# One core's attention and mixture-of-experts kernel: batch 7's positions, tile 1's gate and pair 2's copies take other places in their engines' programs

## The chip, the cores and the metric

One core of one Trainium2 chip runs the whole program. The metric is the device time of one execution in microseconds, lower is better. The kernel before takes 133.32 us in the median of three runs (133.18 to 133.36). All three edits only reorder hand-written instruction streams; one of them also leaves four instructions out whose results nobody reads.

## The reference, cut to what matters

Eight batches of 128 tokens of width 128. An attention block is followed by a reaction-diffusion step, and that by a mixture of eight experts, of which each token takes two:

```python
x = x + attention(condition(x, category))
du = zX * second_difference_along_d(x) + zY * second_difference_along_tokens(x) + zR * x * (1 - x)
logits = du @ Wg                                 # 8 experts
top_vals, top_idx = top_k(logits, 2); probs = softmax(top_vals)
for e in range(8):
    u, v = du @ W1[e], du @ W2[e]
    out += ((u * sigmoid(u) * v) @ W3[e]) * weights[..., e]
return x + out
```

## The kernel before, in words

Five engines run five programs written out by hand, each in its own order; they meet only at semaphores. An engine that waits holds up everything behind that wait in its own program.

**Attention.** The sixteen half batches (`STEPS = 16`) pass in turn through `scores`, `exps`, `transpose_probs_half`, `copy_probsT_half` and `weigh_values`. What follows runs by units: unit u = 0, 1, 2 is a pair of batches, unit 3 is batch 6 and unit 4 is batch 7 (`UNIT`). "Pair 2" is unit 2, batches 4 and 5.

**From attention to routing.** Per unit: the inverse sums are spread by ScalarE (`spread_inverses`), transposed by TensorE (`transpose_inverses`), copied back by ScalarE (`copy_invT`), and VectorE multiplies the attention output by them (`norm_y`). Then come the output projection, the first residual, the update `du` (`diffuse_along`, `diffuse`), the expert scores and `rank_experts`, which writes `chosen_b`. TensorE turns `chosen_b` into positions within each expert's region (`positions`: eleven small products for unit 4), VectorE turns those into row numbers (`find_places`, line 1090 for the count, lines 1093 to 1098 for the places). ScalarE doubles `du` (`repeat_du`, line 802) and writes the gates (`tanh_gap`, `carry_gates`, lines 853 and 860). When places, doubled `du` and gates of a unit are there, GpSimd sends the unit's rows to the sorted array in DRAM with one indirect DMA per batch and choice (`send_tokens`, line 705). Once all sixteen sends have landed, the DMA queue of SyncE loads tile 8 and the seven after it (line 493).

**The expert tiles.** 25 tiles of 128 sorted rows; tiles 0 to 7 hold rows of batches 0 to 3 alone, so they can start before batch 7 is routed. In step t of TensorE's loop: the up products of tile t (`expert_up`, lines 1641 to 1645), the down product of tile t-2 (`expert_down`, line 1666), the transpose of the hidden tile t-1 (`turn_hidden`, line 1657), now and then the transpose of coming input tiles (`turn_x`, line 1611). Expert numbers are loaded into TensorE's sequencer by `load_expert` (line 1621). ScalarE: tanh of tile t (line 879), the weighing of tile t-2's output (`weigh_tile`, line 891), the copy of the transposed hidden tile t-1 (line 886). VectorE: `silu(t)` (line 1206), then `gate_hidden(t)` (line 1213), which writes the hidden tile that `turn_hidden(t)` transposes. GpSimd sends each finished tile back with an indirect DMA (`return_tile`, line 712). SyncE then loads the lines per token, VectorE adds them to the residual, and the result is stored.

In step 2 of TensorE's loop stand, after the down product of tile 0, `positions(4)` and four transposes of the identity (`keep_busy(4, x_bank)`, line 1688). In step 1 of VectorE's loop `find_places(4)` stands between `silu(1)` and `gate_hidden(1)`.

Of the kernel before, what the change touches and what calls it, by code (L numbers as in the profile page):

```python
# [5 lines left out]
def adaln_attention_reaction_moe(  # L6
# [77 lines left out]
    with ctx:  # L84
# [273 lines left out]
        x_lo = sem("x_lo")  # L358
# [21 lines left out]
        x_bank = ps_s[0][:, 512:1024]  # L380
# [370 lines left out]
        def _(act):  # L751
# [34 lines left out]
            def copy_probsT_half(n, i):  # L786
                act.wait_ge(pT_done, 2 * n + 1 + i)
                act.wait_ge(av_done, n - 1)
                nc.scalar.activation(probsT[:, n % 2, QC * i:QC * i + QC, :],
                                     ps_t[:, 512 * i:512 * i + 512].rearrange("j (c i) -> j c i", c=QC), ACT.Copy)\  # L790
                    .then_inc(pT_cp[i], 1)
# [7 lines left out]
            def repeat_du(u):  # L799

                act.wait_ge(du_done, u + 1)
                nc.scalar.activation(pay[:, batches(u), 1, 0:D], pay[:, batches(u), 0, 0:D], ACT.Copy).then_inc(pay_du, 1)
# [31 lines left out]
            def copy_invT(u):  # L834
                act.wait_ge(invT_mm, u + 1)
                if u:

                    act.wait_ge(yT_cp, min(u, 3))
                nc.scalar.activation(invT[:, slots_of(u), :], inv_bank(u).rearrange("h (b i) -> h b i", i=T), ACT.Copy)\
                    .then_inc(pair_cp, 1)  # L840

            def copy_duT(u):
                act.wait_ge(duT_mm, u + 1)
                nc.scalar.activation(duT[:, slots_of(u), :],
                                     choice_bank(u)[:, 0:T * UNIT[u][1]].rearrange("d (b s) -> d b s", s=T), ACT.Copy)\
                    .then_inc(pair_cp, 1)
# [79 lines left out]
                exps(n, QC, 2 * QC)  # L926
            copy_probsT_half(STEPS - 2, 1)
            copy_duT(2)
            copy_probsT_half(STEPS - 1, 0)
            copy_probsT_half(STEPS - 1, 1)  # L930
            spread_inverses(B - 1)
            first_residual(3)
            copy_invT(4)
            tanh_gap(2)
            carry_gates(2)
            repeat_du(2)
            round_x(0)
            round_x(1)
            first_residual(4)
# [32 lines left out]
        def _(dve):  # L972
# [224 lines left out]
            def rest_of_x(g):  # L1197
                n = SIZES[g]
                dve.wait_ge(x_hi, g + 1)
                nc.vector.tensor_tensor(duT_lo[:, g % 2, 0:n, :],  # L1200
                                        turned_x_bank(g)[:, 0:T * n].rearrange("d (n s) -> d n s", n=n),
                                        duT_hi[:, g % 2, 0:n, :].bitcast(F32), ALU.subtract).then_inc(x_lo, 1)
# [6 lines left out]
            def gate_hidden(t):  # L1209
                dve.wait_ge(silu_done, t + 1)  # L1210
                if t >= 2:
                    dve.wait_ge(turned, t - 1)
                nc.vector.tensor_tensor(hidden[:, t % 2, :], silu_u[:, t % 2, :], uv_bank(t)[:, HID:2 * HID], ALU.mult)\  # L1213
                    .then_inc(hid_done, 1)
# [173 lines left out]
            for t in range(1, TILES):  # L1388
                if t == FIRST:
                    rest_of_x(SECOND)  # L1390
                silu(t)
                if t == FIRST:
                    rest_of_x(SECOND + 1)
                if t == 1:
                    find_places(4)
                gate_hidden(t)
                if t == 4:
                    what_is_apart()
                if t == 5:
                    count_more()  # L1400
                if t == 6:
                    tabulate_more()
                if t == 7:
                    tabulate_last()
                if t == TILES - 7:
                    find_tokens()
                if TILES - 6 <= t < TILES - 6 + BACK:
                    mark_tokens(t - TILES + 6)
                if t in (TILES - 4, TILES - 2):
                    add_lines((t - TILES + 4) // 2)  # L1410
                for g in range(3, GROUPS):
                    if g not in (SECOND, SECOND + 1) and t == turn_after(g):
                        rest_of_x(g)
# [4 lines left out]
        def _(pe):  # L1418
# [98 lines left out]
            def transpose_inverses(u):  # L1517
                pe.wait_ge(inv_spread, batches(u).stop)
                if u == 4:

                    pe.wait_ge(exp_done, STEPS)
                else:

                    pe.wait_ge(pT_cp[1], inverse_step(u) - 2)
                for i, b in enumerate(range(batches(u).start, batches(u).stop)):
                    last = nc.tensor.transpose(inv_bank(u)[:, T * i:T * i + T], inv_rep[:, b % 2, :], ident[:, :])
                last.then_inc(invT_mm, 1)
# [87 lines left out]
            def load_expert(t):  # L1615

                if FIRST <= t < FIRST + E:
                    return t - FIRST
                if t in (0, FIRST + E):
                    pe.wait_ge(experts_known, 2 if t else 1)  # L1620
                return pe.value_load(expert_tab[0:1, t:t + 1], min_val=0, max_val=E - 1)
# [167 lines left out]
            end_residual(3)  # L1789
            weigh_values(STEPS - 2)  # L1790
            experts[0] = load_expert(0)
            transpose_inverses(4)
            positions(2)
            weigh_values(STEPS - 1)
            experts[1] = load_expert(1)
            laplace_tokens(3)
# [9 lines left out]
            for t in range(1, TILES + 2):  # L1806
                if t < TILES:
                    if t == FIRST + E:
                        experts[t] = load_expert(t)
                    if t != FIRST:  # L1810
                        expert_up(t, experts[t])
                    if t + 1 < TILES and t + 1 != FIRST + E:
                        experts[t + 1] = load_expert(t + 1)
                if t == FIRST:

                    turn_x(SECOND)
                if t >= 2:
                    expert_down(t - 2, experts[t - 2])
                if t == FIRST:
                    expert_up(t, experts[t])  # L1820
                    turn_x(SECOND + 1)
                if t == 1:
                    transpose_du(4)
                    turn_x(2)
                    positions(3)
                    score_experts(4)
                if t == 2:
                    positions(4)
                    pe.wait_ge(x_lo, 3)
                    keep_busy(4, x_bank)  # L1830
                if t - 1 < TILES:
                    turn_hidden(t - 1)
                if t - 3 >= TILES - BACK:
                    bring_back(t - 3 - TILES + BACK)
                for g in range(3, GROUPS):
                    if g not in (SECOND, SECOND + 1) and t == turn_after(g):
                        turn_x(g)
# [27 lines left out]
```

## Time and profile before

| | |
|---|---|
| Median of three runs | 133.32 us (133.18 to 133.36) |
| The profiled execution | 133.49 us |
| Its span in the trace | 131.7 us, so 1.79 us lie around the span |
| TensorE busy (matmul) | 122.6 us, 93% of the span |
| VectorE busy | 98.9 us, 75% |
| ScalarE busy | 92.3 us, 70% |
| GpSimd busy | 89.1 us, 68% |
| Granted TensorE clock | 1.00 in every slice |

The page of the profile gives such sums. The chain of waits goes back from the last instruction, at each step to what released it. The timeline lists the instructions of an engine in order of time: start in us, duration in us, engine, line, operation, output and inputs, count, and in square brackets the idle time just before and what ended it. Neighbouring instructions of one line are merged, and matmuls overlap, so that the start of the next instruction tells more than an end.

### The profile page before, as it was taken

How to read it: one execution, taken by the hardware profiler on the slowest of the kernel's cores; microseconds unless marked ns; L12 is line 12 of the kernel's file. 1: busy time of each engine (PE TensorE's matmuls, PEld its weight loads, DVE VectorE, ACT ScalarE, POOL GpSimd, SP SyncE). 2: the span in 40 equal slices, each digit the busy share in tenths (PEclk: the TensorE clock that was granted, in tenths of full speed). 3: DMA queues.
4: the chain of work that ended last, by engine and by line, in shares of the span. 5: the costliest groups of instructions: out<-in, count | busy, mean ns of one | idle time of the engine just before them, and what ended most of it. 6: DMA issues, size and time to landing. Idle time of an engine off the chain costs nothing.

```text
span 131.7 us, 3695 instructions
## 1 busy us (share of the span) xinstructions
PE 122.6 (93%) x1063; PEld 86.5 (66%) x1063; DVE 98.9 (75%) x281; ACT 92.3 (70%) x394; POOL 89.1 (68%) x158
## 2 busy tenths in 40 slices
PE   5999999899999999999999899889899999999970
PEld 5978644455665666566557677577678877887960
DVE  4966588988799899797999668576947674889542
ACT  0150999999689899989799676566658785776510
POOL 6989799999986559985693158676654765665000
PEclk9999999999999999999999999999999999999999
DMA  2658989999999900011011221122633321151242
GB/s 53 188 159 231 303 170 307 255 320 303 303 308 303 306 7 0 5 40 40 25 61 43 65 66 61 40 64 61 165 107 86 100 67 38 45 165 43 53 151 80
DMA packets 14270, 17.09 MB, mean 130 GB/s; under 512 B 2085, under 2 KB 12969, under 8 KB 14154
## 3 DMA queue, kind: packets, MB, share of 16 engines
q1 hardware_dynamic: 11321, 14.06, 36.1%
q0 software_dynamic: 1504, 2.24, 6.9%
q10 hardware_dynamic: 1424, 0.56, 1.5%
q8 instruction: 9, 0.15, 0.5%
q14 instruction: 12, 0.09, 0.2%
HBM read 13.31 MB, written 9.85 MB: 176 GB/s over the span
## 4 chain that ended last, share of the span: by engine, by line
PE 59%; POOL 12%; DMA 11%; DVE 7%; issue 7%; ACT 2%; POOLq 0%; DVEq 0%; ACTq 0%; SPq 0%
PE ps_t L1494 12%; PE ps_s L1478 10%; PE ps_m L1512 7%; PE ps_t L1666 6%; DMA coef_rows<-in_condB_zR_dram 6%; POOL y_lines L712 4%; PE ps_s L1641 3%; PE ps_s L1474 3%; PE ps_s L1645 3%; PE ps_s L1642 3%; DMA w_nat<-y_lines 2%; DMA y_lines<-w_nat,x_tiles 2%; PE ps_s L1657 1%; POOL cols_in L551 1%; PE ps_t L1657 1%
## 5 line engine op out<-in xcount | busy, mean ns | idle before, releaser
L829 ACT ACTIVATE probs<-ps_s,neg_max 128x128 f32<-128x128 f32 x128 | 45.5, 407 | 3.3 <-DVE neg_max L975 3.0
L829 ACT ACTIVATION_READ_ACCUMULATOR probs<-ps_s,neg_max 128x1 f32 x128 | 31.7, 248 | 0.0
L712 POOL DMA_INDIRECT y_lines<-w_nat,x_tiles x21 | 20.6, 983 | 13.1 <-issue 7.1
L975 DVE TENSOR_REDUCE neg_max<-ps_s 128x4 f32<-128x512 f32 x32 | 20.8, 682 | 5.3 <-PE ps_s L1478 5.3
L705 POOL DMA_INDIRECT sorted_du<-pay,place_i x16 | 15.8, 986 | 6.4 <-issue 3.5
L1478 PE MATMUL ps_s<-k_slot,qT 32*128 32x512 f32 x64 | 18.0, 640 | 0.0
L1666 PEld LDWEIGHTS ps_t<-w_sb,hiddenT 128*128 128x128 f32 x100 | 13.5, 190 | 6.7 <-issue 5.0
L1494 PE MATMUL ps_t<-ident,probs 128*128 128x128 f32 x128 | 17.8, 279 | 0.0
L1666 PE MATMUL ps_t<-w_sb,hiddenT 128*128 (+1 forms) x100 | 16.7, 290 | 0.9 <-ACT hiddenT L886 0.5
L983 DVE COPY probsT<-ps_t 128x512 f32<-128x512 f32 x25 | 15.9, 665 | 0.7 <-PE ps_t L1494 0.6
L1494 PEld LDWEIGHTS ps_t<-ident,probs 128*128 128x128 f32 x128 | 13.9, 141 | 3.1 <-issue 2.5
L1206 DVE SCALAR_TENSOR_TENSOR cond_w_sb<-cond_w_sb,ps_s 128x256 f32<-128x256 f32 x25 | 10.4, 416 | 7.2 <-ACT cond_w_sb L879 7.1
L879 ACT ACTIVATE cond_w_sb<-ps_s 128x256 f32<-128x256 f32 x25 | 9.6, 382 | 6.5 <-PE ps_s L1645 6.2
L891 ACT ACTIVATE w_nat<-ps_t,x_tiles 128x128 f32<-128x128 f32 x24 | 8.8, 368 | 5.5 <-PE ps_t L1666 4.5
L1641 PE MATMUL ps_s<-w_hi,duT_hi 128*128 (+1 forms) x25 | 12.1, 482 | 0.4 <-ACT duT_hi L871 0.3
L1512 PEld LDWEIGHTS ps_m<-probsT,v_pad 128*32 128x32 f32 x256 | 6.1, 109 | 8.4 <-issue 7.3
L653 POOL TENSOR_TENSOR w_lo<-w_nat,w_hi 128x256 fp32r<-128x256 f32 x16 | 11.2, 729 | 0.2
L1213 DVE TENSOR_TENSOR hidden<-cond_w_sb,ps_s 128x256 f32<-128x256 f32 x25 | 10.5, 420 | 0.8
L1512 PE MATMUL ps_m<-probsT,v_pad 128*32 128x128 f32 x256 | 10.3, 278 | 0.5 <-DVE probsT L983 0.5
L1645 PE MATMUL ps_s<-w_hi,duT_lo 128*128 (+1 forms) x25 | 10.1, 403 | 0.0
L1642 PE MATMUL ps_s<-w_lo,duT_hi 128*128 (+1 forms) x25 | 9.9, 394 | 0.0
L1688 PE MATMUL ps_u<-ident 128*128 128x128 f32 x30 | 6.0, 366 | 1.6 <-POOL ident L543 1.6
(291 smaller groups left out, 255.9 us busy)
## 6 DMA issues: line engine op xcount, KB each, us to landing
sorted_du<-blank_rows SPq DMA_DIRECT2D x1, 5850.0 KB, 21.5
w_nat<-in_L_ffn_W_dram SPq DMA_DIRECT2D x2, 1024.0 KB, 8.7
x_tiles<-sorted_du SPq DMA_DIRECT2D x25, 65.0 KB, 1.9
w_nat<-y_lines SPq DMA_DIRECT2D x4, 256.0 KB, 3.0
x_nat<-in_x_dram SPq DMA_DIRECT2D x2, 256.0 KB, 3.4
y_lines<-x_tiles SPq DMA_DIRECT2D x1, 512.0 KB, 6.5
cond_w_sb<-in_L_cond_W_dram SPq DMA_DIRECT2D x6, 64.0 KB, 2.5
out_dram<-x_nat SPq DMA_DIRECT2D x3, 128.0 KB, 1.8
```

Of the source, the lines that this page charges most:

```text
L705: pool.indirect_dma_start(out=sorted_du, out_offset=bass.IndirectOffsetOnAxis(ap=place_i[:, b // 2, i:i + 1], axis=0), in_=pay[:, b, k, :] ...
L712: pool.indirect_dma_start(out=y_lines, out_offset=bass.IndirectOffsetOnAxis(ap=x_tile(t)[:, D:D + 1].bitcast(I32), axis=0), in_=y_tile(t), ...
L829: last = nc.scalar.activation(probs[:, n % 3, i, :], ps_s[z][:, T * i:T * i + T], ACT.Exp, bias=neg_max[:, z, i:i + 1], accum_out=row_sum[ ...
L975: nc.vector.tensor_reduce(neg_max[:, n % 2, QC * i:QC * i + QC], s_bank(n, i).rearrange("i (c j) -> i c j", c=QC), AX, ALU.max, negate=True)\
L983: nc.vector.tensor_copy(probsT[:, n % 2, QC * i:QC * i + QC, :], ps_t[:, 512 * i:512 * i + 512].rearrange("j (c i) -> j c i", c=QC)).then_ ...
L1478: last = mm(s_bank(n, i), qT[tile, b, :], k_slot[tile, b, :, :], start=False, stop=True, skip_group_check=True)
L1494: last = nc.tensor.transpose(ps_t[:, T * c:T * c + T], probs[:, n % 3, c, :], ident[:, :])
L1512: last = mm(ps_m[32 * c:32 * c + 32, T * (b % 2):T * (b % 2) + T], v_pad[:, QC * b + c, 32 * r:32 * r + 32], probsT[:, z, QC * i + c, :], ...
L1641: mm(uv_bank(t), duT_hi[:, g % 2, j, :], w_hi, start=True, stop=False)
L1642: mm(uv_bank(t), duT_hi[:, g % 2, j, :], w_lo, start=False, stop=False)
L1645: mm(uv_bank(t), duT_lo[:, g % 2, j, :], w_hi, start=False, stop=True).then_inc(uv_done, 1)
L1666: last = mm(y_bank, hiddenT[:, t % 2, c, :], w3_sb[:, of_expert(e), c, :].rearrange("h a d -> h (a d)"), start=c == 0, stop=c == 1)
```

## The change

Three places.

1. ScalarE: `repeat_du(2)` moves from behind `carry_gates(2)` to right behind `copy_duT(2)`, and `copy_invT(4)` moves from ahead of `tanh_gap(2)` to behind `carry_gates(2)`. On TensorE `positions(2)` moves ahead of `transpose_inverses(4)`.
2. TensorE, step 2: `positions(4)` moves ahead of the down product of tile 0, and the four filling transposes with their wait go.
3. VectorE, step 1: `gate_hidden(1)` moves ahead of `find_places(4)`.

```diff
@@ ScalarE @@
             copy_duT(2)
+            repeat_du(2)
             copy_probsT_half(STEPS - 1, 0)
             copy_probsT_half(STEPS - 1, 1)
             spread_inverses(B - 1)
             first_residual(3)
-            copy_invT(4)
             tanh_gap(2)
             carry_gates(2)
-            repeat_du(2)
+            copy_invT(4)
@@ VectorE, in the loop over tiles @@
+                gate_hidden(t)
                 if t == 1:
                     find_places(4)
-                gate_hidden(t)
@@ TensorE @@
             experts[0] = load_expert(0)
+            positions(2)
             transpose_inverses(4)
-            positions(2)
             weigh_values(STEPS - 1)
@@ TensorE, in the loop over tiles @@
+                if t == 2:
+                    positions(4)
                 if t >= 2:
                     expert_down(t - 2, experts[t - 2])
...
-                if t == 2:
-                    positions(4)
-                    pe.wait_ge(x_lo, 3)
-                    keep_busy(4, x_bank)
```

TensorE in step 2, before: behind the up products of tile 2 and the loading of tile 3's expert number stand the down product of tile 0 (1666), `positions(4)` (1579 to 1596), the fillings (1688), the transposes of hidden tile 1 (1657) and of the input tiles 4 to 7 (1611).

```order
L1621 ISA x2
L1666 ISA
L1666 MATMUL ps_t<-w_sb,hiddenT 128x128
L1666 ISA
L1666 MATMUL ps_t<-w_sb,hiddenT 128x128
L1579 MATMUL ps_m<-base_f,ones_f 128x16
L1583 MATMUL ps_m<-chosen_b,ones_b 128x16 x6
L1583 MATMUL ps_m<-chosen_b,ones_b 128x8
L1594 MATMUL ps_m<-chosen_b,before_b 128x16
L1596 MATMUL ps_m<-chosen_b,ones_b 1x64
L1688 MATMUL ps_s<-ident 128x128 x4
L1657 MATMUL ps_t<-ident,hidden 128x128 x2
```

The same place after the change:

```order
L1621 ISA x2
L1579 MATMUL ps_m<-base_f,ones_f 128x16
L1583 MATMUL ps_m<-chosen_b,ones_b 128x16 x6
L1583 MATMUL ps_m<-chosen_b,ones_b 128x8
L1594 MATMUL ps_m<-chosen_b,before_b 128x16
L1596 MATMUL ps_m<-chosen_b,ones_b 1x64
L1666 ISA
L1666 MATMUL ps_t<-w_sb,hiddenT 128x128
L1666 ISA
L1666 MATMUL ps_t<-w_sb,hiddenT 128x128
L1657 MATMUL ps_t<-ident,hidden 128x128 x2
```

The ten rows of positions and down product have changed places, and the fillings are gone.

VectorE in step 1, as one piece of the difference (1206 is `silu(1)`, 1213 `gate_hidden(1)`, 1090 to 1098 `find_places(4)`):

```order
 L1206 SCALAR_TENSOR_TENSOR cond_w_sb<-cond_w_sb,ps_s 128x256
+L1213 TENSOR_TENSOR hidden<-cond_w_sb,ps_s 128x256
 L1090 TENSOR_REDUCE count<-ps_m 1x8
 L1093 TENSOR_TENSOR place<-ps_m,chosen_b 128x16
 L1096 TENSOR_REDUCE place_f<-place 128x2
 L1098 CAST place_i<-place_f 128x2
-L1213 TENSOR_TENSOR hidden<-cond_w_sb,ps_s 128x256
```

The gate now stands ahead of the four instructions that need `positions(4)`.

ScalarE around pair 2, as one piece of the difference (802 is `repeat_du(2)`, 789 the copies of the last probabilities, 839 `copy_invT(4)`, 853 and 860 the gates of pair 2):

```order
 L844 ACTIVATE turned_sb<-ps_u 128x256
+L802 ACTIVATE pay<-pay 128x2x128
 L789 ACTIVATE probsT<-ps_t 128x512 x2
 L782 ACTIVATE inv_rep<-inv_sum 128x128
 L796 ACTIVATE x<-ps_s 128x128
-L839 ACTIVATE turned_sb<-ps_s 128x128
 L853 ACTIVATE gap_t<-gap 128x2
 L860 ACTIVATE pay<-gap_t,quarter 128x2 x2
-L802 ACTIVATE pay<-pay 128x2x128
+L839 ACTIVATE turned_sb<-ps_s 128x128
```

The doubling of pair 2's `du` now stands ahead of the last two copies of probabilities, and the copy of batch 7's inverses behind the gates.

## Rows read from the trace of the kernel before

**Rows 1.** The page: granted clock, chain that ended last by engine, loads of the tiles.

```profile
PEclk9999999999999999999999999999999999999999
...
PE 59%; POOL 12%; DMA 11%; DVE 7%; issue 7%; ACT 2%; POOLq 0%; DVEq 0%; ACTq 0%; SPq 0%
...
x_tiles<-sorted_du SPq DMA_DIRECT2D x25, 65.0 KB, 1.9
```

**Rows 2.** The chain of waits in order of time, 84 to 86 us (start, us, what).

```profile
84.75 0.21 DVE count L1090
...
85.36 0.42 DVE hidden L1213
```

**Rows 3.** The timeline of TensorE, steps 2 and 3 of the tile loop.

```profile
83.27 0.71 PE L1666 MATMUL ps_t<-w_sb,hiddenT 128*128 x4 [0.24 <-issue]
83.91 0.39 PE L1579 MATMUL ps_m<-base_f,ones_f 1*128 1x16 f32 x2
...
84.64 0.66 PE L1688 MATMUL ps_s<-ident 128*128 128x128 f32 x4
85.83 0.44 PE L1657 MATMUL ps_t<-ident,hidden 128*128 128x128 f32 x2 [0.53 <-DVE hidden L1213]
86.10 0.60 PE L1611 MATMUL ps_s<-ident,x_tiles 128*128 128x128 f32 x4
```

**Rows 4.** The timeline of VectorE, 83 to 86 us.

```profile
83.01 0.17 DVE L1081 TENSOR_TENSOR chosen_b<-expert_i,top_i 128x16 bf16<-128x16 int32 x1
83.10 0.41 DVE L1206 SCALAR_TENSOR_TENSOR cond_w_sb<-cond_w_sb,ps_s 128x256 f32<-128x256 f32 x1
...
85.28 0.17 DVE L1098 CAST place_i<-place_f 128x2 int32<-128x2 f32 x1
...
85.69 0.41 DVE L1206 SCALAR_TENSOR_TENSOR cond_w_sb<-cond_w_sb,ps_s 128x256 f32<-128x256 f32 x1
```

**Rows 5.** The timeline of ScalarE, tile 0's weighing.

```profile
84.02 0.37 ACT L891 ACTIVATE w_nat<-ps_t,x_tiles 128x128 f32<-128x128 f32 x1 [0.18 <-PE ps_t L1666]
```

**Rows 6.** The timeline of TensorE, 75 to 77 us.

```profile
75.36 0.30 PE L1526 MATMUL ps_s<-ident,inv_rep 128*128 128x128 f32 x1 [0.35 <-ACT inv_rep L782]
75.64 0.37 PE L1579 MATMUL ps_u<-base_f,ones_f 1*128 1x32 f32 x2
...
76.14 0.64 PE L1512 MATMUL ps_m<-probsT,v_pad 128*32 128x128 f32 x16
```

**Rows 7.** The timeline of ScalarE, 73 to 77 us.

```profile
73.41 0.60 ACT L789 ACTIVATE probsT<-ps_t 128x512 f32<-128x512 f32 x1 [0.35 <-PE ps_t L1494]
...
75.69 0.28 ACT L839 ACTIVATE turned_sb<-ps_s 128x128 f32<-128x128 f32 x1 [0.48 <-PE ps_s L1526]
...
76.48 0.40 ACT L802 ACTIVATE pay<-pay 128x256 f32<-128x256 f32 x1
```

**Rows 8.** The timeline of VectorE, the multiplication by batch 7's inverses.

```profile
76.85 0.29 DVE L1025 TENSOR_TENSOR yT<-ps_m,turned_sb 128x128 f32<-128x128 f32 x1
```

**Rows 9.** The timeline of GpSimd: sends of pair 2 and batch 7, tile 3's return.

```profile
77.65 1.04 POOL L705 DMA_INDIRECT sorted_du<-pay,place_i  x1 [1.03 <-ACT pay L802]
...
85.72 0.96 POOL L705 DMA_INDIRECT sorted_du<-pay,place_i  x1 [0.60 <-DVE place_i L1098]
...
92.37 0.98 POOL L712 DMA_INDIRECT y_lines<-w_nat,x_tiles  x1 [0.54 <-issue]
```

**Rows 10.** The timeline of SyncE's queue, 90 to 91 us: tile 8's load.

```profile
90.74 0.33 SPq L493 DMA_DIRECT2D x_tiles<-sorted_du  x1
```

**Rows 11.** The timeline of TensorE, later tiles: down products 3 and 4; tile 8.

```profile
90.48 0.71 PE L1666 MATMUL ps_t<-w_sb,hiddenT 128*128 x4
...
92.01 0.71 PE L1666 MATMUL ps_t<-w_sb,hiddenT 128*128 x4
...
94.30 0.27 PE L1611 MATMUL ps_s<-ident,x_tiles 128*128 128x128 f32 x1
```

**Rows 12.** The timeline of TensorE, the program's first transposes.

```profile
1.59 4.10 PE L1688 MATMUL ps_u<-ident 128*128 128x128 f32 x18 [1.59 <-POOL ident L543]
```

## The prediction

> **What bounds the kernel now.** I read the page first, then the chain of waits, then the timelines of the engines at each place that the change touches. In the page the reader is to see that TensorE holds 59% of the chain that ended last, with the granted clock at full speed in every slice, that is 2.4 GHz [rows 1]. The chain in order of time says where it leaves TensorE. In the expert tiles it does so once for long, at 84.75: it goes to VectorE's count, its places, then the gate of tile 1 at 85.36, and back to TensorE's transpose of hidden tile 1 at 85.83 [rows 2, 3]. From there on it stays mostly on TensorE, one tile in 1.53 us (92.01 less 90.48) [rows 11], up to the last tile that GpSimd returns; after that come a landing, a load, six additions and a store, which hang on that return. So whatever TensorE gains at 85.83 should arrive at the end, unless an input of a later tile comes too late.
>
> Why is the gate so late? Its own input, `silu(1)`, started at 83.10 and took 0.41 us, so it was ready at 83.51 [rows 4]. But `find_places(4)` stands ahead of the gate, and that waits for `positions(4)`, which stands behind tile 0's down product: down product at 83.27, positions at 83.91, and VectorE starts at 84.75 [rows 2, 3]. TensorE meanwhile runs four fillings (84.64, 0.66 us) and then idles for 0.53 us [rows 3]. The two waits are crossed: TensorE's next tile waits for a gate that waits for TensorE's positions.
>
> **Edit 2 and 3 together, the down product and the gate.** They work only together, so I cost them as one.
>
> Positions: they need `chosen_b` of batch 7, written at 83.01 + 0.17 = 83.18 [rows 4]. TensorE is free for them when it was free for the down product, at 83.27 before; the down product's register work goes behind. So positions start at about 83.25, and last as long as before: 84.64 less 83.91 = 0.73 us until the next instruction can start [rows 3]. The down product then starts at 83.98.
>
> Down product: before, the next group followed 83.91 - 83.27 = 0.64 us behind its start [rows 3]; in the later tiles the hidden transposes follow by 0.44 to 0.55, as those after 90.48 do. I take 0.57 and reach 84.55 for the transposes of hidden tile 1, with 0.44 and 0.64 as the ends (84.42 and 84.62).
>
> Gate: on VectorE it now follows `silu(1)` at once. `silu(2)` follows the gate by 85.69 - 85.36 = 0.33 us in the trace [rows 2, 4], and the gate lasts 0.42 us, so hidden tile 1 is there at about 83.56 + 0.42 = 83.98. That is half a microsecond before TensorE wants it. So the transposes no longer wait at all, they come when TensorE is through with its work.
>
> Gain at this place: 85.83 - 84.55 = 1.28 us. It can be put together the other way too: 0.66 of fillings and 0.53 of idle leave TensorE's path, 1.19 together, plus what the issue gap of 0.24 ahead of the down product gives back, since the register work of the down product can now run while positions do. I take **1.3 us**, with 1.15 and 1.45 as the ends.
>
> What this moves on other engines. Tile 0's down product comes 0.7 us later (83.98 for 83.27), so ScalarE weighs tile 0 at 84.7 instead of 84.02 [rows 5]; it is idle there, and the copy of hidden tile 1 follows the transposes at about 85.0, right behind it. GpSimd is busy with sends until 88 anyway, so tile 0's return does not notice. Positions end 0.66 us sooner, so VectorE's count starts at 84.09 and the places are done at 85.45 - 0.66 = 84.79; `silu(2)` starts at 84.7 instead of 85.69, its tanh having been ready long before. The input tiles 4 to 7 are transposed 1.3 us sooner; they were loaded by 80.
>
> **Edit 1, pair 2.** It costs nothing on the path and gives nothing there.
>
> `transpose_inverses(4)` goes behind `positions(2)`: 76.14 - 75.64 = 0.50 us later, at about 75.87 [rows 6]. Both stand ahead of `weigh_values(15)` and need the same time in either order, so that stays at 76.14. The multiplication that needs both inverses and weighed values starts at 76.85, when the weighed values end (76.14 + 0.64 = 76.78) [rows 6, 8]. The inverses' copy would now run from 76.20 to 76.48. Cover: 0.3 us. ScalarE is free for it then, because the gates of pair 2 now begin right after the residual, near 75.2, and end near 75.9 [rows 7]. If the cover were gone, each tenth beyond would be a tenth on the path.
>
> `repeat_du(2)` (0.40 us) is put ahead of a copy that starts at 73.41 after 0.35 us of idle [rows 7]. Its end overlaps the next instruction's start, so it fits in or delays that copy by under 0.1, and the second copy waits for TensorE anyway. Nothing.
>
> What it does bring is earlier sends. The first send of pair 2 starts at 77.65, released last by the doubled `du`, which ended at 76.88 [rows 7, 9]. Now doubled `du` is long there, and the places are done 0.28 us sooner. I expect the send at 77.4. With the places of batch 7 at 84.8, its first send goes from 85.72 to about 85.1 [rows 9], and tile 8's load from 90.74 to about 90.15 [rows 10].
>
> **Is tile 8 in time?** Its load lands in 1.9 us [rows 1], before at 92.6 and now at 92.05. TensorE transposes it at 94.30 before [rows 11] and at 93.0 now. Slack shrinks from 1.7 to 1.0 us and stays above zero; even had the sends not moved, 0.4 would be left. GpSimd's returns wait for their tiles again from tile 3 on (0.54 us of gap where 0.30 is its own least), so they follow TensorE [rows 9].
>
> **Sum.** 0 (edit 1) - 1.3 (edits 2 and 3) against the profiled execution's own 133.49 us, of which 1.79 lie around the span: 132.2 us. That execution stands 0.17 us above the median of the runs, so for the median: 133.32 - 1.3 = **132.0 us**.
>
> **Rivals.**
>
> *A new wait takes part of it.* After the change TensorE reaches `positions(4)` at 83.2 and `chosen_b` is written at 83.18: a dead heat [rows 4]. Down product, hidden transposes and the whole loop are now queued behind that wait. If ScalarE's or VectorE's work ahead of it slips by 0.3 to 0.6 us, or if the next four tiles' inputs and tanh cannot follow at the new pace, as much is lost: a gain of 0.7, so 132.6 us. Against it: nothing ahead of 83.2 on the path moves by my reading of edit 1.
>
> *The gain is absorbed further on.* Tile 8 would have to come later than 94.3, that is 1.7 us later than it landed. Nothing in the sends points to it; they come sooner. Then the time would stay at 133.3 us.
>
> *Slower: TensorE's clock.* The fillings are there to keep TensorE busy, and they are gone. The clock was granted in full around 85 with a 0.53 us idle in place [rows 1, 3]. The program's first transposes show the other level, 1.2 GHz: 18 of them took 4.10 us, 0.23 us each, against 0.66 us for the four, 0.165 each [rows 3, 12]. A tile of 1.53 us would take about 2.1, 0.6 more. It decides from three such tiles on (1.8 against 1.3 won); with five it is 3.0 - 1.3 = 1.7 us slower, 135.0 us. Against it: the change takes away the idle together with the fillings, so from 83.2 to 86 TensorE has real work with no gap. The Trainium skill (TensorE: Matmul & The Clock Gate, part 1) says that the chip lowers this clock after TensorE has been idle and raises it after sustained activity, which speaks for the fillings; by that rule, too, this change leaves less idle than there was. The same page (part 4) says that transposes do not count as activity in the same way, by which the four fillings kept nothing up in any case.
>
> *The change does less than it says:* the inverses of batch 7 come late because ScalarE is not free at 76.2. It needs 0.3 us to be felt and 1.6 us to turn the sign; I count it with the first rival.
>
> **Chances.** Full gain 0.72; part of it 0.16; a little more than 1.45, since sequencer work that ran ahead may shorten a step, 0.04; absorbed or nothing 0.05; slower 0.03. A measurement of this kernel can tell 0.2%, 0.27 us, from no change. The range: full gain by itself is 131.85 to 132.2 us. To hold eight in ten it takes in the larger gain down to 131.6 and the partial one up to 132.7. Faster by over 0.2%: 0.92. Within 0.2%: 0.05. Slower: 0.03.
>
> **What would show each step.** In the trace of the changed kernel: positions of batch 7 at about 83.25 and the down product of tile 0 at about 83.98; the gate of tile 1 ahead of the count, at about 83.56; the hidden transposes at 84.5 with no idle ahead of them that VectorE ended; the multiplication by batch 7's inverses still at 76.85; the first send at 77.4, batch 7's at 85.1, tile 8's load near 90.15; tile 8's transposes near 93.0 with no wait for a DMA; the span at 130.4. Wrong would be: a wait of TensorE for `chosen_b` at 83.2, a multiplication later than 76.9, idle of TensorE that the loads end between 92 and 97, or a clock below full.

## The result

The changed kernel takes 132.04 us in the median of six runs (131.80 to 133.16), the kernel before, run beside it, 133.34 us. The ratio is 0.990, 95% interval 0.986 to 0.993: faster by 1.3 us. The profiled execution took 131.84 us with a span of 130.1 us, so 1.7 us lie around the span. One thing is needed to read the numbers below: some executions of most kernels have a mean granted clock near 0.987 and take some 1.0 to 1.5 us longer than most of those at 0.99 or more, so the table of the experiments has a column with the latter alone, while its ratios leave out only executions that are over 1.5% above the fastest of their kernel.

### The profile page after: what moved, and what is told of

It is laid out like the page before. It is cut to its first block, busy times and chain, and to the rows that moved or that the text cites. A ratio compares the mean times of both kernels' runs of the same rounds, so it can differ in the third digit from the quotient of the medians.

```text
span 130.1 us, 3687 instructions
## 1 busy us (share of the span) xinstructions
PE 121.7 (94%) x1059; PEld 86.1 (66%) x1059; DVE 99.3 (76%) x281; ACT 92.3 (71%) x394; POOL 89.0 (68%) x158
## 4 chain that ended last, share of the span: by engine, by line
PE 68%; DMA 8%; issue 6%; DVE 5%; ACT 5%; POOL 4%; SPq 2%; POOLq 0%; DVEq 0%; ACTq 0%
PE ps_s L1478 12%; PE ps_t L1494 12%; PE ps_m L1512 7%; PE ps_t L1666 6%; POOL y_lines L712 4%; PE ps_s L1474 4%; DMA x_nat<-in_x_dram 3%; PE ps_s L1641 3%; PE ps_s L1645 3%; PE ps_s L1642 3%; DMA w_nat<-y_lines 2%; ACT probs L829 2%; DMA y_lines<-w_nat,x_tiles 2%; PE ps_t L1526 1%; PE ps_s L1611 1%
## 5 line engine op out<-in xcount | busy, mean ns | idle before, releaser
L829 ACT ACTIVATION_READ_ACCUMULATOR probs<-ps_s,neg_max 128x1 f32 x128 | 32.4, 253 | 0.0
L712 POOL DMA_INDIRECT y_lines<-w_nat,x_tiles x21 | 20.7, 984 | 12.4 <-ACT w_nat L891 6.3
L1512 PEld LDWEIGHTS ps_m<-probsT,v_pad 128*32 128x32 f32 x256 | 6.1, 109 | 8.3 <-issue 7.1
L1512 PE MATMUL ps_m<-probsT,v_pad 128*32 128x128 f32 x256 | 10.3, 278 | 0.3 <-DVE probsT L983 0.3
```

The lines of the kernel that those rows point to most:

```text
L712: pool.indirect_dma_start(out=y_lines, out_offset=bass.IndirectOffsetOnAxis(ap=x_tile(t)[:, D:D + 1].bitcast(I32), axis=0), in_=y_tile(t), ...
L829: last = nc.scalar.activation(probs[:, n % 3, i, :], ps_s[z][:, T * i:T * i + T], ACT.Exp, bias=neg_max[:, z, i:i + 1], accum_out=row_sum[ ...
L1512: last = mm(ps_m[32 * c:32 * c + 32, T * (b % 2):T * (b % 2) + T], v_pad[:, QC * b + c, 32 * r:32 * r + 32], probsT[:, z, QC * i + c, :], ...
```

## The profile after

The page of the changed kernel: the granted clock in 40 slices, and the chain that ended last by engine.

```profile
PEclk9999999999999999999999999999999999999999
...
PE 68%; DMA 8%; issue 6%; DVE 5%; ACT 5%; POOL 4%; SPq 2%; POOLq 0%; DVEq 0%; ACTq 0%
```

The chain stays on TensorE for 68% of the span, where it was 59% [rows 1]. The chain in order of time (start, us, what) no longer passes through VectorE's gate:

```profile
82.99 0.18 DVE chosen_b L1081
83.17 0.08 issue
83.26 0.36 PE ps_m L1579 x2
...
84.03 0.64 PE ps_t L1666 x4
84.67 0.22 PE ps_t L1657 x2
```

Where [rows 2] had count, places and gate from 84.75 to 85.83, it goes from `chosen_b` to positions, down product and hidden transposes. The timeline of TensorE at this place answers to [rows 3]:

```profile
83.26 0.36 PE L1579 MATMUL ps_m<-base_f,ones_f 1*128 1x16 f32 x2 [0.24 <-DVE chosen_b L1081]
...
83.96 0.71 PE L1666 MATMUL ps_t<-w_sb,hiddenT 128*128 x4
84.51 0.38 PE L1657 MATMUL ps_t<-ident,hidden 128*128 128x128 f32 x2
```

No idle time in brackets stands ahead of the transposes of hidden tile 1 (1657). They come at 84.51, 1.32 us sooner. The 0.24 ahead of the positions is put down to `chosen_b`, but the same 0.24 stood there before as "issue": TensorE and `chosen_b` come together. VectorE, answering to [rows 4]:

```profile
83.08 0.41 DVE L1206 SCALAR_TENSOR_TENSOR cond_w_sb<-cond_w_sb,ps_s 128x256 f32<-128x256 f32 x1
83.53 0.42 DVE L1213 TENSOR_TENSOR hidden<-cond_w_sb,ps_s 128x256 f32<-128x256 f32 x1
84.06 0.21 DVE L1090 TENSOR_REDUCE count<-ps_m 1x8 f32<-1x64 f32 x1
...
84.60 0.18 DVE L1098 CAST place_i<-place_f 128x2 int32<-128x2 f32 x1
84.67 0.41 DVE L1206 SCALAR_TENSOR_TENSOR cond_w_sb<-cond_w_sb,ps_s 128x256 f32<-128x256 f32 x1
```

The gate directly follows `silu(1)` and ends at 83.95, half a microsecond before TensorE asks for it. How full TensorE now is, the stretch 83.2 to 86.0 shows (length, then busy time and instructions of each engine, granted clock, DMA share, GB/s), first in the kernel before:

```profile
83.20:86.00 2.80, 2.20 (x21) 1.76 (x22) 1.50 (x7) 1.01 (x4) 1.89 (x3) 1.00 0.20 65
```

and then in the changed one:

```profile
83.20:86.00 2.80, 2.74 (x26) 2.55 (x27) 2.10 (x9) 1.86 (x6) 2.19 (x3) 1.00 0.15 48
```

2.74 of 2.80 us busy, at the full granted clock, without a filling.

Around pair 2, TensorE first (the weighings 14 and 15, `positions(2)` and the inverses between them; answers to [rows 6]):

```profile
74.46 0.64 PE L1512 MATMUL ps_m<-probsT,v_pad 128*32 128x128 f32 x16
75.45 0.37 PE L1579 MATMUL ps_u<-base_f,ones_f 1*128 1x32 f32 x2 [0.35 <-issue]
...
75.88 0.31 PE L1526 MATMUL ps_s<-ident,inv_rep 128*128 128x128 f32 x1
76.11 0.65 PE L1512 MATMUL ps_m<-probsT,v_pad 128*32 128x128 f32 x16
```

then ScalarE's copy of the inverses, VectorE's multiplication by them, and GpSimd's first send of pair 2 and of batch 7 (answer to [rows 7 to 9]), each from its engine's timeline:

```profile
76.22 0.28 ACT L839 ACTIVATE turned_sb<-ps_s 128x128 f32<-128x128 f32 x1 [0.31 <-PE ps_s L1526]
...
76.82 0.29 DVE L1025 TENSOR_TENSOR yT<-ps_m,turned_sb 128x128 f32<-128x128 f32 x1
...
77.02 1.04 POOL L705 DMA_INDIRECT sorted_du<-pay,place_i  x1 [0.30 <-DVE place_i L1098]
...
85.11 0.96 POOL L705 DMA_INDIRECT sorted_du<-pay,place_i  x1 [0.30 <-ACT w_nat L891]
```

Further on (answers to [rows 10, 11]): SyncE's loads from tile 8 on, and TensorE's transpose of tile 8, with no wait ahead of it:

```profile
89.53 3.43 SPq L493 DMA_DIRECT2D x_tiles<-sorted_du  x7
...
92.92 0.27 PE L1611 MATMUL ps_s<-ident,x_tiles 128*128 128x128 f32 x1
```

The last tile that GpSimd returns starts at 120.73 in the kernel before,

```profile
120.73 0.98 POOL L712 DMA_INDIRECT y_lines<-w_nat,x_tiles  x1 [0.60 <-issue]
```

and at 119.43 in the changed one:

```profile
119.43 0.98 POOL L712 DMA_INDIRECT y_lines<-w_nat,x_tiles  x1 [0.63 <-issue]
```

That is 1.30 us sooner, against 1.32 at the hidden transposes: all of it arrives. Behind that return 11.0 us were left before and 10.7 are left now.

## The experiments

The theory: the crossed wait is gone, TensorE's real work closes up, and pair 2's moves touch nothing on the path. Rivals: the fillings held up the clock; only one of the parts matters; pair 2's moves help or cost.

The starts of four instructions carry the comparison, since executions differ by 0.1 to 0.3 us upstream of the change: "w14" is weighing 14 on TensorE (the L1512 ahead of `positions(2)`), "n4" VectorE's multiplication by batch 7's inverses (L1025), "h1" the transposes of hidden tile 1 (L1657), "r20" the last return (L712). In the profiled executions of pair2_alone and without_pair2_again the granted clock was below full in some slices ahead of 70 us, so their span and "r20" are late as a whole; from w14 to r20 it is 1.00, and the differences in their rows are read as those of the others. "Median, full clock" counts executions with a mean granted clock of 0.99 or more, "n" how many of all they are. Times in us.

| kernel | ratio to before, 95% | median, full clock (n) | span | n4-w14 | h1-n4 | h1-w14 | r20 |
|---|---|---|---|---|---|---|---|
| before (two chips) | | 133.36 and 133.43 | 131.7 | 2.49 | 8.98 | 11.47 | 120.73 |
| after | 0.990 (0.986 to 0.993) | 131.96 (5 of 6) | 130.1 | 2.36 | 7.69 | 10.05 | 119.43 |
| gate_alone | 0.994 (0.992 to 0.995) | 132.53 (6 of 6) | 131.0 | 2.48 | 8.29 | 10.77 | 120.04 |
| gate_nofill | 0.993 (0.992 to 0.995) | 132.43 (6 of 6) | 130.3 | 2.48 | 7.80 | 10.28 | 119.72 |
| pos_alone | 0.997 (0.995 to 0.999) | 132.88 (10 of 12) | 131.3 | 2.49 | 8.32 | 10.81 | 120.26 |
| pair2_alone | 0.999 (0.996 to 1.001) | 133.31 (11 of 13) | 142.9 | 2.36 | 8.98 | 11.34 | 132.03 |
| without_pair2 | 0.994 (0.991 to 0.998) | 132.39 (9 of 12) | 131.2 | 2.62 | 7.76 | 10.38 | 120.16 |
| fill_back | 0.996 (0.993 to 0.999) | 132.45 (6 of 12) | 130.7 | 2.37 | 8.12 | 10.49 | 119.83 |
| nofill_alone | 1.002 (0.998 to 1.005) | 133.40 (8 of 12) | 131.9 | 2.47 | 9.06 | 11.53 | 120.92 |
| loads_later | 0.989 (0.984 to 0.994) | 131.75 (4 of 6) | 130.3 | 2.20 | 7.59 | 9.79 | 119.17 |
| after_again | 0.996 (0.992 to 0.999) | 132.25 (6 of 12) | 130.6 | 2.36 | 7.69 | 10.05 | 119.57 |
| without_pair2_again | 0.992 (0.989 to 0.995) | 132.62 (11 of 13) | 135.5 | 2.62 | 7.68 | 10.30 | 124.37 |
| loads_later_again | 0.990 (0.985 to 0.995) | 131.74 (4 of 6) | 130.2 | 2.20 | 7.60 | 9.80 | 119.07 |
| loads_rows_later | 0.989 (0.984 to 0.994) | 131.86 (5 of 5) | 130.1 | 1.97 | 7.71 | 9.68 | 119.14 |

r20 less h1 is 34.86 to 34.98 us in every trace but the two of without_pair2, where it is 35.11 and 35.09. What is won at hidden tile 1 arrives at the last return. The tail behind it differs by half a microsecond (10.6 to 11.1 us) from one execution to the next; that is why shares of 0.1 to 0.5 us are read from the trace and not from the spans.

### gate_alone: edit 3 alone, with positions and fillings as before

```diff
+                gate_hidden(t)
                 if t == 1:
                     find_places(4)
-                gate_hidden(t)
```

> Only the gate of tile 1 moves ahead of find_places(4); TensorE's order and its four fillings stay. Theory (the gate and the order on TensorE are two separate shares, and TensorE's own work is the rest): the gate is done at 83.98, TensorE runs down product, positions and fillings without a wait and reaches the hidden transposes at 84.64 + 0.44 = 85.08, so 0.75 us are won: 132.6 us where before is 133.3. Rival (as the prediction put it, the edits work only together): no gain, 133.3.

Measured: 132.53 us, and h1-n4 falls by 0.69. TensorE's timeline, from the fillings on:

```profile
84.68 0.66 PE L1688 MATMUL ps_s<-ident 128*128 128x128 f32 x4
85.18 0.38 PE L1657 MATMUL ps_t<-ident,hidden 128*128 128x128 f32 x2
```

The idle for the gate is gone, and the hidden transposes now follow the fillings at 0.50 us. Half of the change needs nothing but the gate's new place. That the two edits "work only together" falls with it.

### gate_nofill: the gate's new place, and no fillings

The edit of gate_alone, and on TensorE:

```diff
                 if t == 2:
                     positions(4)
-                    pe.wait_ge(x_lo, 3)
-                    keep_busy(4, x_bank)
```

> The gate ahead of find_places(4) and the fillings gone, but positions(4) still behind the down product of tile 0. Theory: the hidden transposes start when the positions let them, at 84.64, so 1.19 us are won, 132.1 us, within 0.15 of the whole change; the order of positions and down product is worth only that rest. Rival: the order of positions and down product is a large share, then this gains 0.6 us or less, 132.7.

Measured: 132.43 us; h1-n4 falls by 1.18. The timeline shows the transposes directly behind the last product of the positions:

```profile
84.62 0.19 PE L1596 MATMUL ps_m<-chosen_b,ones_b 128*1 128x64 bf16 x1
84.74 0.44 PE L1657 MATMUL ps_t<-ident,hidden 128*128 128x128 f32 x2
```

Of the 1.29 us of the whole change between n4 and h1, 1.18 are here. The order of positions and down product adds 0.11. In the medians the step from gate_alone is smaller (132.53 to 132.43) than in the trace (0.49), and the step from here to the whole change larger (132.43 to 131.96) than in the trace (0.23 between w14 and h1, edit 1 included). The last return moved by 0.32 from gate_alone to here; six executions each don't settle the rest.

### pos_alone: TensorE's half alone

Positions ahead of the down product and no fillings, the gate left behind the places:

```diff
+                if t == 2:
+                    positions(4)
                 if t >= 2:
                     expert_down(t - 2, experts[t - 2])
...
-                if t == 2:
-                    positions(4)
-                    pe.wait_ge(x_lo, 3)
-                    keep_busy(4, x_bank)
```

> TensorE's side of the change alone: positions(4) ahead of the down product, no fillings; the gate stays behind find_places(4). Theory: places are done 0.7 us sooner, the gate starts at 84.67 and the hidden transposes at 85.14: 0.69 us won, 132.6 us. Rival (works only together): 133.3.

Measured: 132.88 us; h1-n4 falls by 0.66. TensorE still waits for the gate:

```profile
84.10 0.71 PE L1666 MATMUL ps_t<-w_sb,hiddenT 128*128 x4
85.28 0.44 PE L1657 MATMUL ps_t<-ident,hidden 128*128 128x128 f32 x2 [0.47 <-DVE hidden L1213]
```

This is the other way to shorten the crossed wait: places, and so the gate, come sooner because the positions do. That 0.69 and 0.66 add up to nearly the 1.29 of both doesn't make them two separate savings: with the gate free, the fillings are worth 0.49 and the order on TensorE 0.11 (gate_nofill), while with the gate behind the places taking the fillings out is worth nothing (nofill_alone, below), which leaves all 0.66 to the order.

### nofill_alone: the fillings alone taken out

```diff
-                    pe.wait_ge(x_lo, 3)
-                    keep_busy(4, x_bank)
```

> The kernel before with the four fillings and their wait taken out, nothing else: TensorE idles about 1.0 us ahead of hidden tile 1's transposes in place of 0.53. Theory: the same time, 133.3 us. Clock rival: TensorE drops to its lower level after the longer idle, transposes of 0.23 us each in place of 0.11 for some stretch, and the time is 1 us or more above before.

Measured: 133.40 us against 133.36, h1-n4 9.06 against 8.98. TensorE's timeline:

```profile
84.69 0.19 PE L1596 MATMUL ps_m<-chosen_b,ones_b 128*1 128x64 bf16 x1
86.00 0.44 PE L1657 MATMUL ps_t<-ident,hidden 128*128 128x128 f32 x2 [1.11 <-DVE hidden L1213]
```

and the stretch from there to the end, read as above:

```profile
83.20:86.20 3.00, 1.65 (x18) 1.37 (x18) 1.70 (x8) 1.15 (x5) 2.01 (x3) 1.00 0.20 67
86.20:131.00 44.80, 40.35 (x263) 32.90 (x261) 29.76 (x84) 27.02 (x77) 22.25 (x23) 1.00 0.31 88
```

The fillings covered a wait and cost nothing while it was there; without them TensorE idles for 1.11 us, is busy for 1.65 of 3.0 us, and is still granted full speed, that is 2.4 GHz, to the end. The pace agrees: from h1 to the last return it takes 34.92 us, against 34.90 in the kernel before. The Trainium skill (TensorE: Matmul & The Clock Gate, part 1) says that the chip lowers this clock after TensorE has been idle. An idle of 1.11 us did not do it here.

### fill_back: the whole change, with the fillings put back

```diff
+                if t == 2:
+                    pe.wait_ge(x_lo, 3)
+                    keep_busy(4, x_bank)
                 if t - 1 < TILES:
                     turn_hidden(t - 1)
```

> The changed kernel with the four filling transposes and their wait put back ahead of hidden tile 1's transposes. Theory: they cost their own time on the path, 4 x 0.11 = 0.44 us: 132.5 us where the changed kernel has 132.0. Clock rival: they hold TensorE's clock up, then this is as fast as the changed kernel or faster, and the granted clock is higher.

Measured: 132.45 us; h1-n4 is 0.43 longer than after the change, and the timeline shows where:

```profile
84.51 0.60 PE L1688 MATMUL ps_s<-ident 128*128 128x128 f32 x4
84.95 0.38 PE L1657 MATMUL ps_t<-ident,hidden 128*128 128x128 f32 x2
```

The fillings take the place at 84.51 that the transposes had. So they are free only in front of a wait, and cost what they last once the wait is gone. There is no sign that they hold up the clock either: with them 6 of 12 executions had a mean granted clock below 0.99, and 6 of 12 without them (after_again, on another chip).

### pair2_alone and without_pair2: edit 1 alone, and all but edit 1

pair2_alone has this on the kernel before, and without_pair2 takes it out of the changed one:

```diff
             copy_duT(2)
+            repeat_du(2)
...
-            copy_invT(4)
             tanh_gap(2)
             carry_gates(2)
-            repeat_du(2)
+            copy_invT(4)
...
+            positions(2)
             transpose_inverses(4)
-            positions(2)
```

> Pair 2's moves alone (repeat_du(2), copy_invT(4), positions(2)). Theory: first send sooner by about 0.6 us (77.0 for 77.65), nothing on the path, multiplication by batch 7's inverses still at 76.85: 133.3 us, within 0.15 of before. Rival: sooner sends or sooner places carry part of the gain, 133.0 or less.

> The changed kernel with pair 2's moves undone. Theory: the whole gain stays, 132.0 us where before is 133.3; tile 8's load leaves near 90.1 rather than 89.5, and TensorE still does not wait for it. Rival: the sooner sends were needed so that tile 8 is in time at the new pace, then up to 0.4 us less gained.

Measured: alone 133.31 us against 133.36, which is no difference that can be told; in its trace n4-w14 is 2.36 against 2.49, and h1-n4 is 8.98 as before. So behind n4 nothing hangs on pair 2 there, and ahead of n4 something does. In the five traces of other kernels with the old order (before, gate_alone, gate_nofill, pos_alone, nofill_alone) n4-w14 is 2.47 to 2.49; in the four with the new order and the loads in place (after, after_again, fill_back, pair2_alone) it is 2.36 or 2.37.

Where the 0.12 us come from, the rows of TensorE tell. The first product of the group between weighings 14 and 15 starts 0.99 or 1.00 us behind w14 in all nine, whichever it is: the transpose of the inverses before (75.36 less 74.36), the positions after (75.45 less 74.46). From there to weighing 15 it takes 0.76 to 0.78 us with the transpose first (76.14 less 75.36) and 0.65 or 0.66 with the positions first (76.11 less 75.45). So the group itself is shorter in the new order; it isn't that a wait for ScalarE's `inv_rep` went. The forecast had both orders as equally long. Why one is shorter isn't shown.

All but edit 1: 132.39 us, and both traces of this kernel show more than the 0.12:

```profile
75.81 0.30 PE L1526 MATMUL ps_s<-ident,inv_rep 128*128 128x128 f32 x1 [0.49 <-ACT inv_rep L782]
...
76.58 0.65 PE L1512 MATMUL ps_m<-probsT,v_pad 128*32 128x128 f32 x16
...
88.36 0.71 PE L1666 MATMUL ps_t<-w_sb,hiddenT 128*128 x4 [0.44 <-issue]
```

The transpose comes 1.14 us behind w14 (75.81 less 74.67) and 1.15 in without_pair2_again, 0.14 later than in the other kernels with the same order; `inv_rep` was there as soon behind w14 as in them (75.05 less 74.67, against 74.74 less 74.36 for its start), and the 0.14 lie inside the load of the expert number, between the end of its read of the table at 75.2 and its next step at 75.4, which follow each other directly in the others. So the bracket names `inv_rep`, but it isn't what made the gap longer. Then h1-n4 is 7.76 and 7.68, next to the 7.69 after the change. But behind h1 the down product of tile 2 waits 0.44 us (0.37 in the other trace) of "issue", where the changed kernel has

```profile
87.58 0.71 PE L1666 MATMUL ps_t<-w_sb,hiddenT 128*128 x4 [0.20 <-issue]
```

Neither gap is a longer wait for another engine, so neither is the sends' doing. Between w14 and r20 this kernel takes 45.49 and 45.39 us, the changed one 44.97 and 44.98: 0.4 to 0.5 us, of which 0.12 are the order of the two groups and the rest are these two gaps. They are in no other trace here, pos_alone and gate_nofill included, which have the same old order around pair 2. Why this one program has them stays open.

### after_again and without_pair2_again: the two side by side, on one chip

The kernels are those of the change and of without_pair2, unchanged.

> The changed kernel once more, on the same chip as the next three. Theory: 1.3 us below before, 132.0 us.

> The changed kernel with pair 2's moves undone, beside the changed kernel on the same chip. Theory (those moves are worth nothing on the path): within 0.15 us of the changed kernel, and from the multiplication by batch 7's inverses to hidden tile 1's transposes 7.7 us as there. Rival: 0.3 us or more above it, as the medians of the last two calls (132.59 and 132.04 us) would have it.

Measured: 132.25 and 132.62 us at the full clock, beside 133.43 of the kernel before. The ratios have it the other way round (0.996 and 0.992), because 6 of 12 executions of after_again and 2 of 13 of the other had the lower clock; at that clock the changed kernel (133.44 to 133.78) is about 1.1 us faster than the one before (134.45 to 134.89), as at the higher one. The difference of 0.37 fits the 0.4 to 0.5 that the traces have between w14 and r20, and is no measure of what the order around pair 2 is worth by itself.

### loads_later: the expert numbers of tiles 0 and 1 loaded later

The 0.35 us "issue" ahead of the positions at 75.45 is no wait for another engine; it stands behind `load_expert(0)`. This kernel is the changed one with both loads behind work that feeds nobody at once:

```diff
-            experts[0] = load_expert(0)
             positions(2)
             transpose_inverses(4)
...
-            experts[1] = load_expert(1)
...
             turn_x(1)
+            experts[0] = load_expert(0)
             start_residual(4)
             end_residual(4)
+            experts[1] = load_expert(1)
```

> The changed kernel, with the load of tile 0's expert number moved from ahead of positions(2) to behind the transposes of input tiles 0 and 1, and tile 1's from ahead of laplace_tokens(3) to behind end_residual(4). Theory (TensorE's sequencer, not a wait, holds positions(2) back by the 0.35 us of issue at 75.45): positions(2) start near 75.0, weigh_values(15) near 75.7 for 76.11, the multiplication by batch 7's inverses near 76.4 for 76.82, and 0.3 to 0.4 us are won: 131.7 us. Rival: the loads only move and hold up the residual of batch 7 or the first up product by as much: 132.0 us.

> The kernel with both loads of expert numbers later, beside the changed kernel on the same chip. Theory: the 0.26 us by which its trace has hidden tile 1's transposes sooner (84.24 for 84.51) reach the end: 0.26 below the changed kernel, 131.75 us. Rival: they are lost before the end, same time.

Measured: 131.75 and 131.74 us; h1-w14 falls from 10.05 to 9.79 and 9.80. TensorE's timeline in loads_later:

```profile
74.45 0.64 PE L1512 MATMUL ps_m<-probsT,v_pad 128*32 128x128 f32 x16
75.02 0.40 PE L1579 MATMUL ps_u<-base_f,ones_f 1*128 1x32 f32 x2
...
75.71 0.65 PE L1512 MATMUL ps_m<-probsT,v_pad 128*32 128x128 f32 x16
```

The gap is gone, and weighing 15 comes 0.39 us sooner behind weighing 14 (1.26 for 1.65), but only 0.26 reach h1. VectorE's timeline, and then TensorE's product that needs n4's result, show the loss:

```profile
76.28 0.45 DVE L1148 CAST row_tab<-front 1x8 int32<-1x8 f32 x1
76.65 0.27 DVE L1025 TENSOR_TENSOR yT<-ps_m,turned_sb 128x128 f32<-128x128 f32 x1
...
76.97 0.49 PE L1543 MATMUL ps_m<-xbo_all,ident 128*128 128x128 f32 x2
```

A cast of eight numbers that takes 0.15 us in the trace of the changed kernel takes 0.45 in both traces with the loads moved, and n4 queues behind it: 0.94 us from weighing 15 to n4 for 0.71. `start_residual(4)` (1543) waits for n4, which ends at 76.92. It starts 0.25 us behind the transpose ahead of it (76.72), where it follows by 0.11 in the changed kernel. So 0.13 of the 0.39 go there. In the changed kernel itself n4 ends at 77.11, 0.23 before TensorE asks for it at 77.34: n4 has some slack, and not every tenth by which it moves is a tenth on the path.

### loads_rows_later: the cast too

```diff
-            tabulate_second()
...
             rest_of_x(1)
+            tabulate_second()
```

> As the last, with VectorE's row table of tiles 8 to 15 moved from ahead of the multiplication by batch 7's inverses to behind rest_of_x(1). It took 0.45 us there in place of 0.15 and the multiplication came at 76.65, although the weighed values were ready at 76.36. Theory (that row table held it up): the multiplication near 76.42, hidden tile 1's transposes near 84.1, 131.6 us. Rival: the residual of batch 7 then waits for the loads in TensorE's sequencer, nothing more is won, 131.75.

Measured: 131.86 us. The cast now stands behind n4:

```profile
76.51 0.29 DVE L1025 TENSOR_TENSOR yT<-ps_m,turned_sb 128x128 f32<-128x128 f32 x1
...
78.04 0.15 DVE L1148 CAST row_tab<-front 1x8 int32<-1x8 f32 x1
```

It takes 0.15 again, n4-w14 falls from 2.20 to 1.97, and h1-w14 from 9.80 to 9.68. TensorE no longer waits for n4:

```profile
76.93 0.48 PE L1543 MATMUL ps_m<-xbo_all,ident 128*128 128x128 f32 x2
```

That is 0.12 us behind the transpose at 76.81, and 0.13 less behind w14 than in loads_later. The rest of n4's 0.23 became slack. With that, 0.37 of the 0.39 us that weighing 15 won reach h1 (9.68 for 10.05). In the medians the three variants can't be told from each other (131.74 to 131.86). They are the fastest kernels here: 1.6 to 1.7 us under the one before, and 0.2 to 0.5 under the change.

## Why the prediction was right, and where it wasn't

**The path at hidden tile 1: right.** 1.3 us were forecast from 85.83 to 84.55, 1.32 measured (84.51). Its parts came as worked out: positions 83.26 (83.25), down product 83.96 (83.98), transposes 0.55 us behind it (0.57), gate 83.53 (83.56), count 84.06 (84.09), `silu(2)` 84.67 (84.7), the weighing of tile 0 at 84.71 (84.7).

**"They work only together": wrong.** Each half of the cure gives half of the gain: the gate 0.69, the order on TensorE with the fillings out 0.66. The forecast took the pair as one and never asked what one alone would do; the sum was right because the pair was what was changed.

**Edit 1 costs nothing and gives nothing: off by 0.12 us.** The step that failed is "both stand ahead of `weigh_values(15)` and need the same time in either order". Measured from the group's first product to weighing 15, the old order takes 0.76 to 0.78 us and the new one 0.65 or 0.66. n4 stood at 76.82, near the 76.85 forecast, only because this execution ran 0.10 us late upstream (w14 at 74.46 for 74.36). That each tenth beyond n4's cover would be a tenth on the path doesn't hold as it stands either: TensorE asked for n4's result 0.23 us after it was there. `repeat_du(2)` ahead of the copy of probabilities costs nothing that can be seen: w14 is 74.37 to 74.59 with it and 74.36 to 74.67 without, in the traces at the full clock.

**The sends: sooner than forecast.** The first went at 77.02, not 77.4. The places ended at 76.74, 0.12 sooner than before where 0.28 was forecast, but the send followed them by 0.28, where before it had followed the doubled `du` by 0.77. It also stands 0.30 behind GpSimd's own last instruction, so which of the two released it can't be told. Batch 7's send at 85.11 (85.1 forecast) is right by luck: not the places at 84.78 hold it, but the send ahead of it, which ends at 84.81 with the 0.30 between two sends. Tile 8's load started at 89.53, where 90.15 was forecast, and its transpose at 92.92 (93.0) without a wait. In without_pair2, where the sends of pair 2 ran 1.1 to 1.2 us later and those of batches 6 and 7 0.8, h1-n4 stayed the same and TensorE waited for no tile: the sooner sends buy slack and no time.

**The end: right in the gain, lucky in the decimals.** Forecast 132.0, measured 132.04. The span fell by 1.6 to 130.1, where 130.4 was forecast; 1.3 of that is the last return and 0.3 the tail behind it, which differs by as much between executions of one kernel. By the trace the change is worth 1.42 between w14 and h1 (11.47 less 10.05, in both executions of the changed kernel): 1.29 behind n4 for the 1.3 forecast, and 0.13 ahead of it for nothing.

**The rivals.** The new wait is the dead heat as described: 0.24 us at 83.26, no more than the gap of before, and no later queue behind it. Absorption: none, 34.9 us from h1 to the last return before and after. The clock did not fall: the granted clock is 1.00 in 83.2 to 86.0, and 1.00 even with the 1.11 us of idle in nofill_alone; in the profiled execution of the changed kernel it is 0.99 from 86 to 130, which cost nothing visible. But the rival was priced too low. The forecast set 0.23 us per transpose at the lower level against 0.165, the four fillings' 0.66 us divided by four. Their step on the path is 0.11 to 0.12 (0.43 us for four in fill_back, 0.49 in gate_alone), so a tile at the lower level could take up to twice its 1.53 us, and one such tile would have eaten the gain. Nor do the rows of the granted clock show the lower level at the program's start, which the pace of 0.23 us gives away (length, busy time and instructions of each engine, granted clock, DMA share, GB/s; then TensorE's timeline):

```profile
0.00:4.00 4.00, 2.41 (x12) 2.41 (x13) 2.06 (x1) 0.00 (x0) 2.90 (x12) 1.00 0.36 93
...
6.66 0.60 PE L1688 MATMUL ps_u<-ident 128*128 128x128 f32 x4
```

The forecast's last argument, that transposes do not count as activity in the same way (the Trainium skill, TensorE: Matmul & The Clock Gate, part 4) and so kept nothing up, isn't borne out by this trace. TensorE had run nothing but transposes before 6.66 us, and a transpose took 0.421 us from 1.6 to 5.3 us and 0.272 at 6.66. What speaks against the rival is the measured pace and nofill_alone.

Why some executions run at 0.987 stays open, and so does whether the change makes them commoner: on one chip it was 5 of 23 of the kernel before and 6 of 12 of the changed one, on another 6 of 12 with the fillings back.

## What to carry to other kernels

When engine A waits for B, look at what stands ahead of the awaited instruction in B's program: if that in turn waits for A, either side can be turned round alone, and the second turn is worth only what is left. Fillings are free only in front of a wait; take them out together with it. To read shares of a tenth of a microsecond, measure from an instruction just ahead of the change to one just behind it, since upstream drift and the tail are larger than the shares. Take marks on the path: n4, as an instruction with slack, moved by more than what it cost. And a kernel with one edit undone is a new program, with gaps of its own (0.14 and 0.2 us in without_pair2), so read the undone edit where it stands and not from the sum.

## What the runs showed of the hardware that was not expected

- Reading one expert number into TensorE's sequencer leaves a gap of 0.35 us ahead of the next matmul that the trace shows as "issue"; taking the load away from there brought that matmul 0.42 us nearer to its predecessor (0.57 us for 0.99).
- A cast of eight numbers in VectorE took 0.45 us instead of 0.15 with the loads of the expert numbers moved (two traces of two), and 0.15 again once it stood elsewhere. In time it overlaps TensorE's read of the table of expert numbers, which lies beside the cast's output; that this is the cause was argued and not shown.
- GpSimd starts an indirect DMA 0.27 us after the input that came last when that is VectorE's places (batch 7's send in the kernel before, 85.72 less 85.45), but 0.77 us after ScalarE's doubled `du` (pair 2's first send in the kernel before and in without_pair2). Sends in a row follow each other at 1.26 us (0.96 and 0.30).
- The profile's granted clock is 1.00 over the first 4 us, although the transposes there take 0.421 us each and follow each other at 0.23, against 0.272 and 0.11 to 0.12 later. At the program's start the level has to be read from the pace.
